# Pooling on TensorE, the skip term on GpSimd, a tail in halves, and new step orders in an attention and state-space layer

## The diff under test

- Image 1's input is read by a transfer from ACT's queue; the identity matrix, with a pooling matrix of 32 columns beside it, moves to SP's queue behind image 0's input.
- Pooling by fours is now a product of the normalised rows with the pooling matrix, copied out by ACT. The second pair of transposes and VectorE's reduction are gone.
- The skip term u * D is multiplied by GpSimd and enters the transposed sum with transposes; the product with the diagonal matrix is gone.
- The last unit's scan, its product with C, its sum, the gating and the projection are done by halves of the inner dimension, with the halves in banks 1 and 0, the projection in bank 2 and the last filter in bank 3.
- All five engines get new sequences of steps.

```diff
     "PE": """
-        xn/0 xn/1 landmarks/0 K/0 v/0 landmarks/1 N.0/0 v/1 N.1/0 K/1 N.0/1 NT.0/0 N.1/1 NT.1/0 sums/0 NT.0/1
-        N_values/0 NT.1/1 w/0 sums/1 N_values/1 Y0/0 w/1 turn_weights/0 square.0/0 L.0/0 cube.0/0 Y0/1
-        fold_back/0 square.1/0 square.0/1 fold_projections/0 cube.1/0 cube.0/1 L.0/1 square.1/1 square.2/0
-        cube.1/1 cube.2/0 LT.0/0 square.2/1 square.3/0 L.1/0 cube.2/1 cube.3/0 LT.0/1 square.4/0 square.3/1
-        L.1/1 cube.3/1 cube.4/0 LT.1/0 square.4/1 square.5/0 L_sums/0 cube.5/0 cube.4/1 L_values/0 LT.1/1 proj/0
-        square.5/1 f/0 cube.5/1 L_sums/1 L_values/1 norm/0 fold_late/0 conv/0 proj/1 res/0 x2T/0 f/1 delta/0
-        bc/0 norm/1 conv/1 x2T/1 b.0/0 res/1 duT/0 b.7/0 bc/1 delta/1 drive.1/0 duT/1 sum.0/0 b.0/1 drive.2/0
-        b.7/1 sum.1/0 drive.1/1 drive.3/0 sum.0/1 drive.2/1 drive.4/0 sum.2/0 drive.3/1 sum.1/1 drive.5/0
-        drive.4/1 sum.3/0 drive.6/0 sum.2/1 drive.5/1 sum.4/0 sum.5/0 sum.3/1 sum.4/1 drive.6/1 sum.6/0 skip/0
-        sum.5/1 turn_y/0 sum.7/0 skip/1 sum.6/1 out/0 turn_y/1 sum.7/1 g/0 out/1 g/1
+        xn/0 landmarks/0 K/0 xn/1 v/0 landmarks/1 N.0/0 v/1 N.1/0 K/1 N.0/1 NT.0/0 NT.1/0 N.1/1 N_values/0
+        sums/0 w/0 NT.0/1 NT.1/1 Y0/0 N_values/1 sums/1 square.0/0 turn_weights/0 w/1 cube.0/0 L.0/0 square.1/0
+        fold_back/0 Y0/1 cube.1/0 fold_projections/0 square.0/1 square.2/0 L.0/1 LT.0/0 cube.0/1 cube.2/0 L.1/0
+        square.1/1 square.3/0 LT.0/1 cube.1/1 cube.3/0 L.1/1 square.2/1 square.4/0 cube.2/1 cube.4/0 LT.1/0
+        square.3/1 square.5/0 L_sums/0 cube.5/0 cube.3/1 L_values/0 square.4/1 proj/0 f/0 cube.4/1 LT.1/1 x2T/0
+        square.5/1 L_sums/1 cube.5/1 norm/0 fold_late/0 conv/0 res/0 L_values/1 proj/1 f/1 delta/0 bc/0 x2T/1
+        norm/1 conv/1 res/1 duT/0 b.0/0 delta/1 bc/1 drive.1/0 b.0/1 b.7/0 sum.0/0 duT/1 drive.2/0 b.7/1 sum.1/0
+        drive.1/1 drive.3/0 sum.0/1 drive.2/1 drive.4/0 sum.2/0 drive.3/1 sum.1/1 drive.5/0 drive.4/1 sum.3/0
+        drive.6/0 sum.2/1 sum.4/0 drive.5/1 sum.3/1 sum.4/1 sum.5/0 drive.6/1 sum.6/0 sum.5/1 turn_y/0 y.0/0
+        y.1/0 out/0 sum.6/1 out.1/0 turn_y/1 y.0/1 y.1/1 out/1 out.1/1 g/0 g/1
     """,
...
     "POOL": """
-        K_sum/0 landmarks/0 mamba_weights/0 K_sum/1 pickers/0 G.0/0 landmarks/1 G.1/0 G.0/1 G.1/1 G.2/0 G.3/0
-        G.2/1 G.3/1 G.4/0 G.5/0 G.4/1 G.5/1 ffn1/0 diag.1/0 ffn1/1 diag.2/0 scan.0/0 scan.1/0 scan.0/1 scan.2/0
-        scan.1/1 scan.3/0 scan.2/1 scan.4/0 scan.3/1 scan.5/0 scan.4/1 scan.6/0 scan.5/1 scan.7/0 scan.6/1
+        landmarks/0 K_sum/0 landmarks/1 pickers/0 mamba_weights/0 K_sum/1 G.0/0 G.1/0 G.2/0 G.0/1 G.1/1 G.3/0
+        G.2/1 G.4/0 G.5/0 G.3/1 G.4/1 G.5/1 ffn1/1 ffn1/0 diag.1/0 diag.2/0 skip/0 skip/1 scan.0/0 scan.1/0
+        scan.0/1 scan.2/0 scan.1/1 scan.3/0 scan.2/1 scan.4/0 scan.3/1 scan.5/0 scan.4/1 scan.6/0 scan.5/1
+        scan.7/0 scan.6/1
     """,
     "DVE": """
-        x/0 x/1 xn/0 xn/1 pool/0 landmarks/0 pool/1 K/0 landmarks/1 K_sum/0 N.0/0 N.1/0 K/1 N.0/1 NT.0/0 N.1/1
-        NT.1/0 K_sum/1 sums/0 NT.0/1 NT.1/1 w/0 Y0/0 w/1 sums/1 S.0/0 L.0/0 cube.0/0 Y0/1 S.1/0 S.0/1 L_sub.0/0
-        cube.0/1 cube.1/0 S.1/1 S.2/0 L.0/1 cube.1/1 cube.2/0 L_sub.0/1 S.2/1 S.3/0 L.1/0 cube.3/0 cube.2/1
-        L_sub.1/0 S.3/1 S.4/0 L.1/1 cube.3/1 cube.4/0 L_sub.1/1 S.5/0 S.4/1 cube.5/0 L_sums/0 L_values/0
-        cube.4/1 proj/0 S.5/1 ffn1/0 stats/0 cube.5/1 norm/0 L_sums/1 conv/0 L_values/1 cut_v/0 proj/1 u/0
-        cut_res/0 ffn1/1 stats/1 sres/0 delta/0 norm/1 soft/0 conv/1 bc/0 cut_v/1 drive.0/0 u/1 cut_res/1
-        scan.0/0 sres/1 delta/1 bc/1 soft/1 scan.1/0 drive.0/1 scan.0/1 scan.2/0 scan.1/1 scan.3/0 scan.2/1
-        scan.4/0 scan.3/1 scan.5/0 scan.4/1 scan.6/0 drive.7/0 scan.5/1 scan.7/0 scan.6/1 drive.7/1 scan.7/1
-        gated/0 hc.7/1 out/0 gated/1 ffn2/0 out/1 ffn2/1
+        x/0 xn/0 x/1 landmarks/0 xn/1 K/0 landmarks/1 K_sum/0 N.0/0 N.1/0 K/1 N.0/1 NT.0/0 NT.1/0 N.1/1 K_sum/1
+        sums/0 w/0 NT.0/1 NT.1/1 Y0/0 S.0/0 sums/1 w/1 cube.0/0 S.1/0 L.0/0 Y0/1 cube.1/0 L_sub.0/0 S.2/0 S.0/1
+        L.0/1 L_sub.0/1 cube.0/1 cube.2/0 L.1/0 S.1/1 S.3/0 L_sub.1/0 cube.1/1 cube.3/0 S.2/1 S.4/0 L.1/1
+        cube.2/1 cube.4/0 S.3/1 S.5/0 L_sub.1/1 cube.5/0 cube.3/1 L_sums/0 L_values/0 S.4/1 proj/0 ffn1/0
+        cube.4/1 stats/0 S.5/1 norm/0 cube.5/1 L_sums/1 conv/0 cut_v/0 L_values/1 cut_res/0 u/0 proj/1 ffn1/1
+        stats/1 delta/0 norm/1 soft/0 conv/1 sres/0 cut_v/1 bc/0 cut_res/1 u/1 drive.0/0 sres/1 scan.0/0 delta/1
+        bc/1 soft/1 scan.1/0 drive.0/1 scan.0/1 scan.2/0 scan.1/1 scan.3/0 scan.2/1 scan.4/0 scan.3/1 scan.5/0
+        scan.4/1 scan.6/0 drive.7/0 scan.5/1 last.0/0 last.1/0 scan.6/1 drive.7/1 gated.0/0 last.0/1 gated.1/0
+        hc.0/1 last.1/1 hc.1/1 gated.0/1 gated.1/1 out/0 out/1 ffn2/0 ffn2/1
...
+TAB, TABW = table_layout(("ident", P), ("pool", NL // TT), ("qmask", HH), ("kmask", HH),
                          ("part1", 1), ("part2", 1), ("pick", NS), ("halfsum", P))
+FIRST = P + NL // TT
...
+    put("pool", p[:, None] // POOLED == np.arange(NL // TT)[None, :])
...
+            sp.dma_start(xin[:, 0], x[0].rearrange("(t p) c -> p t c", p=P)).then_inc(x_in[0], 16)
+            sp.dma_start(tb[:, 0:FIRST], tab[:, 0:FIRST]).then_inc(I["ident_in"], 16)
             sp.dma_start(wqkv[:, :], W_attn).then_inc(I["qkv_in"], 16)
-            sp.dma_start(tb[:, P:], tab[:, P:]).then_inc(I["tab_in"], 16)
+            sp.dma_start(tb[:, FIRST:], tab[:, FIRST:]).then_inc(I["tab_in"], 16)
...
-                for k in range(2):
-                    for t in range(TT):
-                        mm = pe.transpose(bank(b, k)[:, t * P:(t + 1) * P], a_xn[b][:, t, :], ident)
+                for t in range(TT):
+                    mm = pe.matmul(bank(b, 1)[:, t * (NL // TT):(t + 1) * (NL // TT)], a_xn[b][:, t, :], const("pool"),
+                                   start=True, stop=True)
                 mm.then_inc(S["a_xT_ps"], 1)
+                turn(bank(b, 0), a_xn[b], S["a_xT_ps"])
...
+                def add_turned(a, first, last):
+                    for d in range(DT):
+                        for t in range(TT):
+                            mm = pe.matmul(bank(b, 0)[:, t * DI + d * P:t * DI + (d + 1) * P],
+                                           a[:, d, t * P:(t + 1) * P], ident, is_transpose=True,
+                                           start=(first and d == 0 and t == 0),
+                                           stop=(last and d == DT - 1 and t == TT - 1))
+                    return mm
                 if k == 0:
                     pe.wait_ge(S["duT_ready"], b + 1)
+                    pe.wait_ge(E["G_ready"][b], NITER + 2)
+                    add_turned(skip[b], True, False)
+                for n in range(NQ):
+                    mm = add_turned(hc[b][:, k % 2, :, n, :], False, k == NU - 2 and n == NQ - 1)
+                mm.then_inc(E["sum_ps"][b], 1)
+
+            def y_rows(b, d):
+
+                return bank(b, 1 - d)[:, 0:T]
+
+            def sum_last(b, d):
+
+                if NU - 1 in POOL_UNITS[b]:
+                    pe.wait_ge(E["hc_ready"][b], NU)
+                for n in range(NQ):
+                    if NU - 1 not in POOL_UNITS[b]:
+                        pe.wait_ge(S["last_hc"], NQ * d + n + 1)
+                    mm = pe.matmul(y_rows(b, d), ident, hc[b][:, (NU - 1) % 2, d, n, :], start=False, stop=(n == NQ - 1))
+                mm.then_inc(E["sum_ps"][b], 1)
+
+            def turn_y(b, _):
+
+                pe.wait_ge(S["yT_part_ready"], b + 1)
+                pe.wait_ge(E["dBu_ready"][b], NU)
                 for d in range(DT):
-                    for n in range(NQ):
-                        if k == NU - 1:
-                            if k not in POOL_UNITS[b]:
-                                pe.wait_ge(S["last_hc"], NQ * d + n + 1)
-                            mm = pe.matmul(bank(b, 1)[:, d * T:(d + 1) * T], ident, hc[b][:, k % 2, d, n, :],
-                                           start=False, stop=(d == DT - 1 and n == NQ - 1))
-                            continue
-                        for t in range(TT):
-                            mm = pe.matmul(bank(b, 0)[:, t * DI + d * P:t * DI + (d + 1) * P],
-                                           hc[b][:, k % 2, d, n, t * P:(t + 1) * P], ident, is_transpose=True,
-                                           start=(k == 0 and d == 0 and n == 0 and t == 0),
-                                           stop=(k == NU - 2 and d == DT - 1 and n == NQ - 1 and t == TT - 1))
-                mm.then_inc(E["sum_ps"][b], 1)
-
-            def skip_u(b, _):
-
-                last = [j for j in range(NU) if DRIVEN[b][j] == "D"]
-                if last:
-                    pe.wait_ge(E["dBu_ready"][b], last[-1] + 1)
-                else:
-                    pe.wait_ge(S["bc_hi"], 2 * b + 2)
-                pe.wait_ge(I["wconv_ready"], 1)
-                for d in range(DT):
```

(148 more changed lines are left out.)

7 lines of the change are left out of this document (2 added, 5 removed).

## What the kernel has to compute

```python
def attention(x, W_attn, W_proj):            # 16 heads of 8 channels
    q, k, v = split(x @ W_attn)
    q_l, k_l = mean of each 4 rows of q, of k            # 64 landmarks
    L = softmax(q @ k_l.T)
    P = iterative_inv(softmax(q_l @ k_l.T))              # 6 iterations
    N = softmax(q_l @ k.T)
    return (L @ (P @ (N @ v))) @ W_proj

def mamba(x, ...):                           # 256 inner channels, 16 states
    x_, res = split(x @ W_in)
    u = silu(conv(x_) + conv_b)
    delta, Bm, Cm = split(u @ W_x)
    delta = softplus(delta @ W_dt + b_dt)
    for t in range(256):                     # the scan
        state = exp(delta[t] * A) * state + delta[t] * Bm[t] * u[t]
        y[t] = sum over states of state * Cm[t]
    y = y + u * D                            # the skip term
    return (y * silu(res)) @ W_out

def ffn(x, w, bias):
    return real(ifft(fft(x) @ w)) + bias

x = x + attention(layernorm(x)); x = x + ffn(layernorm(x))
x = x + mamba(layernorm(x));     x = x + ffn(layernorm(x))
```

## Baseline

| | before |
|---|---|
| time, median of 3 runs | 145.4 us (145.27 to 147.39) |
| span of the profiled execution, slowest core | 143.9 us (142.9 to 143.9 over the cores) |
| TensorE (PE) busy | 130.4 us, 91% |
| VectorE (DVE) busy | 117.2 us, 81% |
| ScalarE (ACT) busy | 92.2 us, 64% |
| GpSimd (POOL) busy | 60.8 us, 42% |
| chain that ended last, by engine | PE 71%, DVE 18%, ACT 3%, issue 3%, DMA 3% |

### Profiler output for the unedited kernel

How to read it: one execution, slowest core, us unless ns; L and a number is a source line. 1 busy time by engine, 2 the same in 40 slices (tenths; PEclk the granted TensorE clock), 3 DMA queues, 4 the chain that set the end, 5 groups by cost and what they waited for, 6 DMA issues and landing times.

```text
span 143.9 us, 4114 instructions; the slowest of 8 cores (142.9 to 143.9 us)
## 1 busy us (share of the span) xinstructions
PE 130.4 (91%) x1681; PEld 104.3 (72%) x1681; DVE 117.2 (81%) x213; ACT 92.2 (64%) x233; POOL 60.8 (42%) x59
## 2 busy tenths in 40 slices
PE   6689999999999999999889858578999999999991
PEld 2277877869697978795677636456788899999990
DVE  0757998467889897689778999599999999999873
ACT  3244898143647474644379979799999999940301
POOL 8000566114651541300000600606999989997000
PEclk9999999999999999999999999999999999999999
DMA  4798720000000000000000070077625323200011
GB/s 91 115 228 121 107 75 0 5 0 7 5 5 0 5 5 5 5 0 5 0 0 0 12 209 11 5 67 224 145 43 178 68 82 46 100 5 0 0 33 40
DMA packets 8050, 7.37 MB, mean 51 GB/s; under 512 B 2496, under 2 KB 5728, under 8 KB 8032
## 3 DMA queue, kind: packets, MB, share of 16 engines
q1 hardware_dynamic: 7888, 7.05, 22.7%
q10 hardware_dynamic: 144, 0.07, 0.2%
HBM read 6.82 MB, written 0.29 MB: 49 GB/s over the span
## 4 chain that ended last, share of the span: by engine, by line
PE 71%; DVE 18%; ACT 3%; issue 3%; DMA 3%; DVEq 0%; SPq 0%
PE PS L724 11%; PE PS L758 7%; PE PS L544 6%; PE PS L547 4%; DVE arena L1453 3%; PE PS L554 3%; PE PS L595 3%; PE PS L483 3%; PE PS L601 3%; PE PS L493 3%; PE PS L679 3%; DMA xin<-in_L_attn_a_x 3%; PE PS L754 2%; DVE conv L1378 2%; PE PS L415 2%
## 5 line engine op out<-in xcount | busy, mean ns | idle before, releaser
L1176 POOL TENSOR_TENSOR arena<-arena,c_ring 128x1024 f32<-128x1024 f32 x15 | 35.1, 2363 | 15.0 <-DVE arena L1453 14.1
L1453 DVE TENSOR_TENSOR_SCAN arena<-arena,PS 128x1024 f32<-128x1024 f32 x16 | 35.9, 2277 | 0.7 <-PE PS L724 0.6
L1050 ACT ACTIVATE arena<-delta_all,negA 128x255 f32<-128x255 f32 x64 | 26.5, 498 | 0.2 <-DVE arena L1453 0.2
L1149 POOL TENSOR_TENSOR work<-work 128x432 f32<-128x432 f32 (+1 forms) x12 | 11.5, 969 | 26.5 <-DVE work L1286 26.5
L544 PE MATMUL PS<-work 64*64 64x72 f32 x576 | 21.6, 225 | 0.0
L544 PEld LDWEIGHTS PS<-work 64*64 64x64 f32 x576 | 19.3, 133 | 0.1
L724 PE MATMUL PS<-arena 128*128 128x256 f32 x80 | 19.0, 384 | 0.2 <-DVE arena L1453 0.2
L867 ACT ACTIVATE arena<-PS 128x512 f32<-128x512 f32 (+1 forms) x12 | 8.9, 746 | 13.1 <-PE PS L758 6.3
L724 PEld LDWEIGHTS PS<-arena 128*128 128x128 f32 x80 | 14.4, 190 | 3.0 <-issue 1.3
L758 PE MATMUL PS<-tb,arena 128*128 128x128 f32 x112 | 14.1, 273 | 0.2 <-POOL arena L1176 0.2
L758 PEld LDWEIGHTS PS<-tb,arena 128*128 128x128 f32 x112 | 12.8, 141 | 1.3 <-POOL arena L1176 0.4
(11 more groups left out here) (195 smaller groups left out, 275.2 us busy)
## 6 DMA issues: line engine op xcount, KB each, us to landing
c_ring<-c_dram SPq DMA_DIRECT2D x16, 256.0 KB, 4.5
df<-in_dft SPq DMA_DIRECT2D x1, 384.0 KB, 3.5
xin<-in_L_attn_a_x SPq DMA_DIRECT2D x2, 128.0 KB, 3.4
win<-in_L_attn_b_W_in SPq DMA_DIRECT2D x1, 256.0 KB, 6.2
convw_b<-in_L_attn_b_conv_w SPq DMA_DIRECT2D x1, 256.0 KB, 6.1
xT<-in_xT SPq DMA_DIRECT2D x2, 128.0 KB, 2.4
out_x<-m_xn SPq DMA_DIRECT2D x2, 128.0 KB, 1.8
wqkv<-in_L_attn_a_W_attn SPq DMA_DIRECT2D x1, 192.0 KB, 4.2
```

What stands on the lines that cost most here:

```text
L1050: ins = act.activation(dA[b][:, k % 2, d, n, 1:T], delta[b][:, d, 1:T], ACT.Exp, scale=negA[:, d, NQ * k + n:NQ * k + n + 1])
L1149: pool.tensor_tensor(Gz[b][:, 0:LINE, c0:ZC], Gz[b][:, 0:LINE, c0:ZC], Sz[b][:, 0:LINE, c0:ZC], ALU.subtract).then_inc(E["G_ready"][b], 1)
L1176: pool.tensor_tensor(hc[b][:, k % 2].rearrange("p d n t -> p d (n t)"), hst[b][:, k % 2].rearrange("p d n t -> p d (n t)"), c_ring[b][:, k ...
L1453: dve.tensor_tensor_scan(flat(hst[b][:, k % 2]), flat(dA[b][:, k % 2]), flat(driven(b)), 0.0, ALU.mult, ALU.add).then_inc(E["h_ready"][b], 1)
```

## On the chip

The kernel now needs 1.5% more time.

| | before | after |
|---|---|---|
| time, median of 4 runs | 145.34 us | 147.38 us (146.9 to 147.99) |
| ratio, 95% interval | | 1.0146 (1.0111 to 1.018) |
| spans of the eight cores, profiled execution | 142.9 to 143.9 us | 143.8 to 145.7 us |
| mean granted clock | 0.996 to 1.000 | 1.000 on three cores, 0.988 on five |

What follows compares the result with a forecast made beforehand. TensorE bounds 8 to 62 us, a VectorE and ScalarE latency chain 62 to 103, then TensorE, VectorE and GpSimd are about full. 145.4 - 1.2 (start) - 0.4 (middle) - 1.5 (tail) = 142.3 us, range 140.5 to 144.3.

Steps and rivals of the forecast that it cites:

- room to be filled: Middle, 80 to 95 us: TensorE, busy for only 10.38 of 15 us, can take image 1's products; 0.4 us gained.
- half an iteration further ahead: Middle: image 0 leads by this much more, so image 1's products can fill its chain; part of the 0.4 us.
- The start: Start: image 0's landmarks lose two detours through image 1, ScalarE's copy replaces transposes and a reduction; 1.2 us, nearly all kept.
- Image 1 in the middle: Middle: image 1's own chain sets when the scans run on, so the gain was counted as 0.4 us.
- The skip term: Tail: products of 0.86 us per image leave, four transposes each of about 0.44 us come in; alone this brings little.
- The tail: End: projection ahead of image 0's last filter, both filters under the statistics, against a 0.5 us wait and smaller instructions; 1.5 us.
- GpSimd's two skip products: Before GpSimd's scan products: some 1.2 us each, falling where it idles (4.38 us busy of 15).
- The way to the other side: Before the scans: new sequences delay image 1's chain by some 3 us, full engines can't make it up; 145.8 us.

## Afterwards

### Why the prediction was wrong

The forecast was 142.3 us, within 140.5 to 144.3; the kernel took 147.38 us beside 145.34 us before.

**Main cause: TensorE's clock, about half of the loss.** The prediction read the low busy time of TensorE from 80 to 95 us as room to be filled, and counted 0.4 us gained there. That step failed. In the middle, ahead of image 1's scans, the new sequences leave TensorE only 1.89 us of work between 84 and 88 us (3.48 before, on the same core). On five of eight cores its clock then falls to 1.2 GHz, just where image 1's delta and its B and C rows are computed: 2.97 and 1.75 us where 1.99 and 1.03 are usual. With nine idle products in that gap and no other edit, the clock stayed at full speed on all cores and the ratio to the kernel before fell from 1.0146 to 1.0039 (0.9994 to 1.0084). The difference of the ratios is 1.6 us with wide intervals; by the medians it is 1.0 us, and by the traces 0.8 to 1.1 us on a core whose clock fell. The prediction didn't ask what a new order does to the clock, though its rows showed it at 1.00. The Trainium skill has the rule in "TensorE: Matmul & The Clock Gate", section "Part 1: The HAM clock gate": the low clock is the default and activity lifts it. This case agrees as far as it goes: with products in the gap the clock stays up.

**The other half: image 0's own chain.** Image 0 was to run half an iteration further ahead, so that image 1's work would fill its chain. It does run ahead: its x, the result of the first filter, is ready 0.7 us sooner in the mean of eight cores. But the work that fills the chain also delays it. From that x to image 0's u, the input of the scan, it takes 10.87 us on every core and not 9.50, as VectorE does two steps of image 1 and a wait of 0.53 us between x and its normalised rows, where one step of 0.42 us stood. So u comes 0.7 us later in the mean than before (70.7 and 70.0 us after the first statistics). With the old sequences and the new operations it was 9.51 us from x to u again, and 70.2 us in all, so this belongs to the new sequences; the two steps were not moved by themselves. The worst core needs 72.1 us to u, 1.4 above the mean, where it was 0.6 before. The cores part for the most part between 49 and 59 us, in the iterations of the inverse, and why is open.

**The start, forecast as 1.2 us and nearly all kept: wrong.** The landmarks did start 1.0 us sooner. But VectorE's new order normalises image 1 behind image 0's landmarks, its rows are ready at 10.3 us and not 7.8, and the first product of the scores N starts 0.3 us later than before, counted from the end of the first statistics. TensorE was full behind the start, but the work that filled it included image 1's, which now came too late.

**Image 1 in the middle: nothing gained.** Its u follows image 0's 0.6 us sooner, but from u to du, the product of delta and u, it takes 8.63 us and not 7.97, at full clock. VectorE is held up by GpSimd's first scan product, which used to fall beside idle time: a cast takes 1.80 us instead of 0.28. Put behind du, that product no longer stood in the way, and the stretch took 7.05 us.

**The skip term: the work was sized right and its place was missed.** Two products, 0.86 us together, left each image's tail, and four transposes (0.43 us) came into its first sum. The prediction counted both and expected little of them. But the transposes stand in the scan stage ahead of drive products that VectorE waits for, 0.75 us instead of 0.32, and this stage grew by 0.44 us (0.63 with the old sequences). That the transposes are what it grew by is read from the traces. The time saved in the tail fell where GpSimd and VectorE set the pace.

**The tail, forecast as 1.5 us: measured 0.43.** The projection does come ahead of both filters, and the last half is gated 0.9 us sooner after the last drive product (7.30 us, 8.19 before). The step that failed is what follows. The prediction laid the filters under "the statistics" and took VectorE's own work there for free. VectorE now does both images' statistics after the last gate, 4.37 us in all to its end, where it was 3.90. The halves alone, with the old sequences, gave 0.04 us.

**GpSimd's two skip products** (1.04 us each, forecast as 1.2) fell into idle time, as forecast, and cost it nothing.

The way to the other side that the prediction named, a delay of image 1's chain before the scans by 3 us, was near the right place but not the size: counted from the first statistics, image 1's du comes 0.6 to 2.2 us later on the eight cores than in the mean before. The 145.8 us given for it is also not the sum, as 142.3 and 3 make 145.3. And the range ended at 144.3, with no room for it.

### What to carry to other kernels

Before a new order of work opens a gap on TensorE, look at what follows the gap: if it is on the chain that everything waits for, a few idle products can keep the clock, as nine did here. When one image is to run ahead and the other to fill its chain, count the filling steps on every engine of that chain, and not only on the one with room. A gain at the start of a two-image pipeline is only kept if the second image's steps are not pushed back by it; follow both images to the first product that needs the second. When an operation is moved to another engine, ask what it meets there and whether its result enters a stage that is full.

### What the runs showed of the hardware

- **GpSimd holds VectorE up for its whole instruction.** While GpSimd's product of two tensors ran (2.35 to 2.45 us), a one-input VectorE operation on SBUF took 2.61 us instead of 0.39, a cast 1.80 instead of 0.28, and a product of two SBUF tensors 2.21 instead of 0.69. Scans with one input in PSUM kept their 2.28 us beside such products. At the start, even an operation of 2 elements per partition took 0.86 us instead of 0.16. The Trainium skill's "SBUF — State Buffer", section "SBUF: two separate sides", calls the pair of ports that both share "an exclusive lock, not a bandwidth split". This case agrees: the held operations end 0.03 to 0.55 us behind GpSimd's.
- **A hold-up moves when only one engine is shifted.** GpSimd's product shifted by one step met the next VectorE operation of that kind, and the stretch changed by 0.06 us (8.63 to 8.57).
- **The same program keeps or loses its clock by core.** Of eight cores with the same gaps of 1.4 and 0.76 us on TensorE, five lost the clock and three didn't, in one execution; the slowest of them counts.
